# A residual of gathered matrix products: T made one step ahead of its products, fewer turns on TensorE, stores from ScalarE

### What does this kernel compute?

```python
def reference(x, itok, T):            # x (8, 512, 512), itok (8,), T (100, 512, 512), all float32 but itok
    Tb = T[itok - 1]                  # one 512x512 matrix for each batch b
    return x + jnp.einsum('bij,bjk->bik', Tb, x)
```

### What does the change do?

T for pair k+1 is made at step k, one step ahead of its products. TensorE turns units 0, 1 and 2 only; VectorE turns unit 3 and all that follow. Units 0 to 3 are made one by one, ahead of step 1. The loads of T for units 3 to 6 become 64 KB pieces like the later ones; the load of x for batch 1 is issued ahead of the pieces of unit 3. ScalarE cuts x halves in another order in steps 0 and 1 and issues the stores, 512 KB at the end of each step; SyncE issues the loads of T alone, and the last stores. The diff, cut:

```diff
-    BY_PE = [N, N - 1] + [0] * (B - 2)
+    BY_PE = N - 1
...
         def T_pairs(k):
-            return [p for p in {0: [], 1: [2, 3]}.get(k, [k + 2]) if p < PAIRS]
+            return [p for p in [k + 1] if 2 <= p < PAIRS]
         def x_halves(k):
+            return [h for h in {0: [2, 3], 1: []}.get(k, [k + 2]) if h < 2 * B]
+        def copied_halves(k):
             return [h for h in [k + 2] if h < 2 * B]
         def xD_halves(k):
             return [h for h in [k + 1] if 2 <= h < 2 * B]
         def by_pe(U):
-            return U % N < BY_PE[U // N]
+            return U < BY_PE
...
             if b == 0:
-                return {0: (1, 1), 1: (2, 1), 2: (N, 1)}
-            pe = BY_PE[b]
-            return {n: (min(n + 2, pe), 1) for n in range(0, pe, 2)} | {n: (n + 1, G) for n in range(pe, N)}
+                return {0: (1, 1), 1: (3, 1), 3: (N, G)}
+            return {n: (n + 1, G) for n in range(N)}
...
@@ -162,19 +164,16 @@
                 return sp.snap(t, min_val=0, max_val=K - 1)
             t = matrix(itok_row[0:1, 0:1])
-            load_T(sp, t, 0)
+            load_T(sp, t, 0, range(BY_PE))
             load_x(sp, 1)
+            load_T(sp, t, 0, range(BY_PE, N))
             sp.wait_ge(itok_loaded, 16)
             for b in range(1, T_SLOTS):
                 load_T(sp, matrix(itok_sb[0:1, b:b + 1]), b)
-            for b in range(B - 1):
-                if b + T_SLOTS < B:
-                    t = matrix(itok_sb[0:1, b + T_SLOTS:b + T_SLOTS + 1])
-                    wait_turned(sp, (b + 1) * N)
-                    load_T(sp, t, b + T_SLOTS)
-                for n in (2, N):
-                    sp.wait_ge(sum_ready, b * N + n)
-                    store(sp, b, slice(n - 2, n), stored[b % OUT_SLOTS])
+            for b in range(T_SLOTS, B):
+                t = matrix(itok_sb[0:1, b:b + 1])
+                wait_turned(sp, (b - T_SLOTS + 1) * N)
+                load_T(sp, t, b)
             sp.wait_ge(sum_ready, UNITS - 1)
             store(sp, B - 1, slice(N - 2, N - 1), last_stored)
...
-            for k in range(PAIRS):
+            seed(0)
+            cut_T(2)
+            cut_x_half(2)
+            cut_T(3)
+            seed(1)
+            copy_xH_half(2)
+            cut_x_half(3)
+            load_x(act, 2)
+            for k in range(1, PAIRS):
                 b = k // 2
                 seed(2 * k)
-                for U in single_units(k)[:1]:
-                    cut_T(U)
                 for h in x_halves(k):
                     cut_x_half(h)
-                for p in T_pairs(k)[:1]:
+                for p in T_pairs(k):
                     cut_T_pair(p)
-                if k % 2 == 0 and k and b + 2 < B:
+                if k % 2 == 0 and b + 2 < B:
                     if b >= 2:
                         act.wait_ge(sum_ready, (b - 1) * N)
                     load_x(act, b + 2)
                 seed(2 * k + 1)
-                for U in single_units(k)[1:]:
-                    cut_T(U)
-                for h in x_halves(k):
+                for h in copied_halves(k):
                     copy_xH_half(h)
-                for p in T_pairs(k)[1:]:
-                    cut_T_pair(p)
-                if k == 0:
-                    load_x(act, 2)
+                if k < PAIRS - 1:
+                    act.wait_ge(sum_ready, 2 * k)
+                    store(act, (k - 1) // 2, slice(2, N) if k % 2 == 0 else slice(0, 2), stored[(k - 1) // 2 % OUT_SLOTS])
...
-            for k in range(PAIRS):
-                for U in single_units(k)[:1]:
-                    cut_T(U)
+            cut_x_half(2)
+            cut_T(2)
+            cut_x_half(3)
+            cut_T(3)
+            for k in range(1, PAIRS):
                 for h in x_halves(k):
                     cut_x_half(h)
-                for U in single_units(k)[1:]:
-                    cut_T(U)
                 for p in T_pairs(k):
                     cut_T_pair(p)
...
-            for k in range(PAIRS):
-                for p in T_pairs(k)[:1]:
-                    turn_pair(p)
+            turn(3)
+            cut_T(2)
+            cut_T(3)
+            sum_up(0)
+            for k in range(1, PAIRS):
+                for p in T_pairs(k):
+                    turn(2 * p)
+                    turn(2 * p + 1)
                 for h in xD_halves(k):
                     cut_x_half(h)
-                if k:
-                    sum_up(2 * k - 1)
-                for U in single_units(k):
-                    cut_T(U)
-                for p in T_pairs(k)[:1]:
+                sum_up(2 * k - 1)
+                for p in T_pairs(k):
                     cut_T_pair(p)
-                for p in T_pairs(k)[1:]:
-                    turn_pair(p)
                 sum_up(2 * k)
-                for p in T_pairs(k)[1:]:
-                    cut_T_pair(p)
...
-            for k in range(PAIRS):
+            multiply_high(0)
+            turn(1)
+            multiply_low(0)
+            turn(2)
+            multiply_high(1)
+            multiply_low(1)
+            multiply_diff(0)
+            for k in range(1, PAIRS):
                 multiply_high(2 * k)
-                if k == 0:
-                    turn(1)
                 multiply_low(2 * k)
-                for U in single_units(k)[:1]:
-                    turn(U)
-                for p in T_pairs(k)[:1]:
-                    if k != 2:
-                        turn_pair(p)
-                if k:
-                    multiply_diff(2 * k - 1)
-                if k == 2:
-
-                    turn_pair(T_pairs(k)[0])
+                multiply_diff(2 * k - 1)
                 multiply_high(2 * k + 1)
                 multiply_low(2 * k + 1)
-                for U in single_units(k)[1:]:
-                    turn(U)
                 multiply_diff(2 * k)
-                for p in T_pairs(k)[1:]:
-                    turn_pair(p)
             multiply_last_diff(UNITS - 1)
```

More of the change, by code:

```diff
@@ L88, in cond_resid @@
         block = ctx.enter_context(nc.Block())
-        def single_units(k):
-            return [2, 3] if k == 0 else []
         def T_pairs(k):
-            return [p for p in {0: [], 1: [2, 3]}.get(k, [k + 2]) if p < PAIRS]
+            return [p for p in [k + 1] if 2 <= p < PAIRS]
         def x_halves(k):
+            return [h for h in {0: [2, 3], 1: []}.get(k, [k + 2]) if h < 2 * B]
+        def copied_halves(k):
             return [h for h in [k + 2] if h < 2 * B]
@@ L138, in load_x, with load_T @@
             eng.dma_start(x_sb[b % X_SLOTS][:, tiles], x_part[b, :, tiles]).then_inc(x_loaded[b % X_SLOTS], 16)
-        def load_T(eng, t, b):
+        def load_T(eng, t, b, blocks=range(N)):
             s = b % T_SLOTS
             for n, (end, pieces) in T_transfers(b).items():
+                if n not in blocks:
+                    continue
                 if pieces == 1:
@@ L330, in turn @@
                                     ).then_inc(turned_by_dve, 1)
-            def turn_pair(p):
-                for U in (2 * p, 2 * p + 1):
-                    if not by_pe(U):
-                        turn(U)
             def cut_T(U):
@@ L404, in turn @@
                 done.then_inc(turned_by_pe, 1)
-            def turn_pair(p):
-                for U in (2 * p, 2 * p + 1):
-                    if by_pe(U):
-                        turn(U)
             def multiply_high(U):
```

### Where does the old version spend its time?

How to read it: one execution, slowest core, us unless ns; L and a number is a source line. 1 busy time by engine, 2 the same in 40 slices (tenths; PEclk the granted TensorE clock), 3 DMA queues, 4 the chain that set the end, 5 groups by cost and what they waited for, 6 DMA issues and landing times.

```text
span 105.0 us, 1790 instructions
## 1 busy us (share of the span) xinstructions
PE 97.5 (93%) x452; PEld 81.2 (77%) x452; DVE 84.4 (80%) x96; ACT 67.2 (64%) x86; POOL 73.2 (70%) x38
## 2 busy tenths in 40 slices
PE   4958999999699999999999999999999999999960
PEld 4947888888488888888888888888888888888840
DVE  0273764897999999999999999999999999932250
ACT  0955696777468687777777778686868677711110
POOL 2000569996989797989898999989898969830000
PEclk9999999999999999999999999999999999999997
DMA  1999999993599967995599698999896970422064
GB/s 54 335 227 399 409 267 283 311 190 87 152 303 330 360 161 250 327 385 141 201 357 333 221 179 314 190 367 237 337 203 207 414 297 3 200 115 84 0 257 142
DMA packets 19163, 25.27 MB, mean 241 GB/s; under 512 B 2130, under 2 KB 15186, under 8 KB 18258
## 3 DMA queue, kind: packets, MB, share of 16 engines
q1 hardware_dynamic: 17568, 17.18, 54.7%
q10 hardware_dynamic: 1586, 8.00, 22.9%
HBM read 16.78 MB, written 8.39 MB: 240 GB/s over the span
## 4 chain that ended last, share of the span: by engine, by line
PE 81%; DMA 5%; DVE 5%; ACT 2%; issue 2%; SPq 2%; DVEq 0%
PE same L420 26%; PE same L431 26%; PE diff L442 25%; DMA T_sb<-T 5%; PE turned L403 3%; SPq L158 1%; DVE TL L345 1%; DVE turned L328 1%; DVE xD L321 1%; ACT TH_r L218 1%; ACT xH_copy L205 1%; DVE out_sb L380 1%; DVE out_sb L353 1%; PE same L394 1%; SPq L144 0%
## 5 line engine op out<-in xcount | busy, mean ns | idle before, releaser
L291 POOL TENSOR_TENSOR TD_r<-TH_r,TL 128x1024 fp32r<-128x1024 f32 x14 | 33.8, 2413 | 7.0 <-issue 6.1
L420 PE MATMUL same<-xH,TH_r 128*128 128x512 f32 x128 | 34.6, 392 | 0.0
L442 PE MATMUL diff<-xD,TD_r 128*128 128x512 f32 x124 | 33.7, 392 | 0.9 <-DVE xD L321 0.9
L278 POOL TENSOR_TENSOR xL<-x_sb,xH 128x1024 fp32r<-128x1024 f32 x14 | 33.8, 2413 | 1.0
L431 PE MATMUL same<-xL,TL 128*128 128x512 f32 x128 | 34.4, 390 | 0.0
L226 ACT ACTIVATE diff<-same 128x512 f32<-128x512 f32 x31 | 18.0, 582 | 20.2 <-PE same L431 12.9
L431 PEld LDWEIGHTS same<-xL,TL 128*128 128x128 f32 x128 | 24.0, 188 | 5.0
L420 PEld LDWEIGHTS same<-xH,TH_r 128*128 128x128 f32 x128 | 23.8, 188 | 5.1 <-ACT TH_r L211 0.2
L442 PEld LDWEIGHTS diff<-xD,TD_r 128*128 128x128 f32 x124 | 22.9, 188 | 6.1 <-DVE xD L321 1.3
L328 DVE STREAM_TRANSPOSE turned<-T_sb 128x512 f32<-128x512 f32 x25 | 26.6, 1122 | 0.2
L353 DVE TENSOR_TENSOR out_sb<-x_sb,diff 128x512 f32<-128x512 f32 x31 | 21.7, 699 | 6.1 <-PE diff L442 6.1
(11 more groups left out here) (20 smaller groups left out, 19.4 us busy)
## 6 DMA issues: line engine op xcount, KB each, us to landing
out<-out_sb SPq DMA_DIRECT2D x14, 512.0 KB, 4.6
T_sb<-T SPq DMA_DIRECT2D x100, 64.0 KB, 4.1
x_sb<-x ACTq DMA_DIRECT2D x6, 1024.0 KB, 6.6
T_sb<-T SPq DMA_DIRECT2D x2, 512.0 KB, 7.0
x_sb<-x SPq DMA_DIRECT2D x1, 1024.0 KB, 8.5
T_sb<-T SPq DMA_DIRECT2D x3, 256.0 KB, 5.3
x_sb<-x ACTq DMA_DIRECT2D x2, 256.0 KB, 3.4
x_sb<-x ACTq DMA_DIRECT2D x1, 512.0 KB, 4.4
```

The source lines that it names most:

```text
L278: nc.gpsimd.tensor_tensor(half(xL, h), x_sb[b % X_SLOTS][:, i:i + 2], half(xH, h).bitcast(fp32), ALU.subtract).then_inc(xL_ready, 2)
L291: nc.gpsimd.tensor_tensor(TD_r[s][:], TH_r[s][:].bitcast(fp32), TL[s][:].bitcast(fp32), ALU.subtract).then_inc(TD_ready, 2)
L420: nc.tensor.matmul(same[U % 2][:], TH_r[p][:, i, j], xH[s][:, j], start=(j == 0), stop=False)
L442: done = nc.tensor.matmul(diff[U % 2][:], TD_r[p][:, i, j], xD[s][:, j], start=False, stop=(j == N - 1), skip_group_check=True)
```

### How long did it take before?

| | before |
|---|---|
| time, median of 3 runs | 107.26 us (107.07 to 107.99) |
| the profiled execution's own time | 107.73 us |
| its span | 105.0 us |
| TensorE busy with matmuls | 97.5 us (93% of the span) |
| VectorE busy | 84.4 us (80%) |
| GpSimd busy | 73.2 us (70%) |
| ScalarE busy | 67.2 us (64%) |
| HBM traffic | 240 GB/s over the span |
| granted TensorE clock, share of full speed | 0.995 |

### Faster or slower?

Faster: a run takes 2.2% less time than it did.

The changed kernel takes 104.88 us (median of 10 runs, 104.39 to 106.26) against 107.33 us (median of 10 runs, 106.7 to 107.99) for the kernel before: a ratio of 0.978, 95% interval 0.9741 to 0.9819, or 2.45 us less.

A forecast was written before the change was run, and what follows sets the result against it. TensorE and VectorE were both taken as full in the steady part, so the gain lies in the ramp: 1.7 + 0.9 - 0.4 = 2.2 us off 107.26 gives 105.1 us, range 103.9 to 107.3 us.

The forecast's parts named there:

- Four turns give back 1.7 us: In the ramp, TensorE drops its turns of units 3 to 6; two held products back 0.87 us, so four return about 1.7 us.
- The wait of 0.9 us for the cut of x goes: Around 29 us, TensorE's 0.91 us wait in mid-product for VectorE's cut of x was taken as gone.
- New stalls of 0.4 us, for the low cut of T: Before the products of pair 2 or 3, T made one step ahead leaves little slack: a stall of some 0.4 us.
- Sum: 1.7 + 0.9 - 0.4 = 2.2 us: Turns and wait saved, less the new stall: 2.2 us off 107.26 us, giving 105.1 us.
- The steady part keeps its length though VectorE has no room: After the ramp, TensorE and VectorE are both busy 20.00 of 20 us; VectorE's step equals TensorE's, so the length stays.
- VectorE's four further turns fit into the ramp: Between 15 and 30 us, VectorE's four more turns (4.5 us) mostly fit: 3.3 us were idle and pair 3 is turned later.
- the other side: VectorE lacks room for its turns or T lands late; TensorE follows it every step: about 109.2 us; slower by over 1%: 0.14.
- Stores on ScalarE cost nothing: In the steady part, ScalarE is busy 15.16 of 20 us, so moving the stores there should cost nothing.

### Why was the prediction right?

The prediction was 105.1 us (103.9 to 107.3); the kernel takes 104.88 us instead of 107.33 us, a ratio of 0.978 (0.9741 to 0.9819). The main cause is that the ramp, from the products of unit 0 to those of unit 6, is shorter (18.07 us instead of 19.77 us in the traces), so that the steady part begins earlier after the first products; its own length stays the same (69.88 us from there to the last whole difference product, 69.91 us before). Two things shorten the ramp, about equally: TensorE no longer waits for the cut of x in the middle of a product, and it no longer makes four of its seven turns. With TensorE's turns of units 3 to 6 and the whole-row loads of their T put back, and all else as in the changed kernel, the time is 106.13 us, a ratio of 0.9898 (0.9824 to 0.9973): about 1.1 us of the gain are left and 1.25 us are gone.

Point by point:

- *Four turns give back 1.7 us.* The trace of before shows 1.65 us for them between the products, and a little more: the product right behind a turn took 1.02 us to the start of the next one instead of 0.91 us, three times, which the prediction left out and which makes 1.97 us. They do not arrive whole, because VectorE makes them now, and the low cuts behind its turns come later. Net of that the turns are worth 1.25 us by the medians.
- *The wait of 0.9 us for the cut of x goes.* Right, with a little more in it: the difference product of unit 4, which it split, took 2.09 us from its start to the start of the next one (27.29 to 29.38 us) instead of 0.91 us, so 1.18 us. With the shorter lead and TensorE's old turns the ramp went from 19.77 to 18.57 us, which is this amount. The wait went because VectorE, which takes its work in order, no longer has the low cut of pair 3 and the turns of pair 4 in front of that cut: it began at 27.55 us before and begins at 25.63 us now.
- *New stalls of 0.4 us, for the low cut of T.* Too small: the profiled execution lost 0.54 and 0.70 us before the products with the low cuts of units 2 and 4, and 0.25 us more because the product behind each wait took 1.03 us or 1.04 us, 1.49 us in all. The second was foreseen. In the kernel with the stores put back into SyncE's queue, which runs the same program on TensorE and VectorE, it was the only one, 0.61 us (21.08 to 22.60 us, less 0.91 us) and 0.12 us behind it, 0.73 us in all. The first wasn't foreseen: the pieces of T for unit 3, issued after a 1 MB load of x, came 0.66 us after VectorE was ready for them, and the low cut of the unit before it had to wait behind that turn. With the stores put back this wait was absent, and the ramp was 17.31 instead of 18.07 us.
- *Sum: 1.7 + 0.9 - 0.4 = 2.2 us.* With the measured sizes it is 1.97 + 1.18 - 0.73 = 2.42 us for the kernel with the stores put back, whose ramp was 2.46 us shorter than that of before, and 1.97 + 1.18 - 1.49 = 1.66 us for the profiled execution, whose ramp was 1.70 us shorter. So all three terms were too small, and that the errors largely cancel in the sum is luck. Why the medians (2.45 us) lie near the first is only argued: the profiled execution of after has a longer span (103.5 us) than most of its other runs, of which eight of eleven lie at or below 103.2 us.
- *The steady part keeps its length though VectorE has no room.* Right. VectorE is busy 20.00 of 20 us between 40 and 60 us, as before, and TensorE never waits.
- *VectorE's four further turns fit into the ramp.* Right. The prediction gave as a reason that pair 3 is no longer turned that early, and otherwise took the shorter lead as a cost (less slack for the low cut); that reason carries more than it was given, since the shorter lead is what makes room. With VectorE turning units 3 to 6 and ScalarE storing, but T made two steps ahead, the kernel took 110.58 us: VectorE then turned pairs 3 and 4 ahead of the cut of x that TensorE needed, and TensorE waited 3.40 us. That is near the time of the other side that the prediction had named (109.2 us, with TensorE following VectorE in every step), but not by that mechanism: TensorE stood still in the ramp, its clock fell behind the wait, and in the steady part it never waited.
- *Stores on ScalarE cost nothing.* Right: in the kernel before, that move alone gave a ratio of 1.0003 (0.9966 to 1.004). What the prediction did not see is that the changed kernel needs it. With the stores left in SyncE's queue it took 112.15 us, because the first of them stood behind 52 pieces of T at 0.61 us each on average, and VectorE waited 6.60 us for the output tile that it was to free. The Trainium skill, "DMA: Bandwidth & Descriptors", section "Issuing engines are not separate DMA queues", says that issuing from several engines saves only the issue time, which is "usually small relative to the DMA itself". Here the trace differs in what that time is worth: a store's 0.34 us of issue is small, but the 31.55 us of issues ahead of it were not.

The new order of x's cuts on ScalarE and the load of x for batch 1 ahead of unit 3's pieces of T were not tried by themselves. The load was in its new place in the kernel with T two steps ahead too, which was slower; the order of the cuts is part of what is called the shorter lead here. In the trace of before, the cut of x that TensorE waited for stood behind other work of VectorE and not behind ScalarE.

### What carries over to other kernels?

When two engines are both full in the steady part, look for the gain in the ramp: ask what the fuller engine does there for later steps while another one waits for something that is needed now. Preparing an operand further ahead is not free of cost, since in an engine that works in program order the early work stands in front of the urgent work; here one step of lead less, with the order of the cuts that goes with it and the same turns on VectorE, is the difference between 110.58 and 104.88 us. And a load that is cut into more pieces lengthens the queue that issues them, so whatever else stands in that queue, such as a store that frees a buffer, has to move with it.

### What did the runs show of the hardware?

A TensorE wait of 3.40 us, in the kernel that made T two steps ahead with VectorE turning units 3 to 6 and ScalarE storing, cost more than itself. The granted clock was 1.00 up to the end of the wait, and 0.61, 0.50, 0.50 and 0.68 in the four microseconds from 32 us on, then 1.00 again; 0.50 is the lower of its levels, 1.2 GHz of 2.4. In that stretch three products of four matmuls took 1.55, 1.71 and 1.09 us from start to start (32.05, 33.60, 35.31, 36.40 us) instead of 0.91 us, so 1.6 us were lost after the wait was over. The changed kernel with its stores put back into SyncE's queue shows the same after its stall: TensorE stood for 4.1 us more than a product takes (41.87 to 46.87 us), the granted clock was 0.50 from 48 to 52 us, and the four products from 46.87 us took 7.14 us, 0.48 us of them idle, instead of 3.64 us. The waits of 0.38 and 0.47 us in the changed kernel left the clock at 1.00. The Trainium skill, "TensorE: Matmul & The Clock Gate", Part 1, says that the gate has two rates, half and full, and follows how busy the engine has been; the trace agrees, with 0.50 and 1.00.

A 64 KB piece of T held SyncE's queue for longer than the issuing instruction lasts, which is 0.32 us in the median (116 of them in the changed kernel). With the stores put back into that queue, 15 pieces between 8.42 and 15.43 us followed one another at 0.50 us from start to start, and with longer gaps between others the average over 52 pieces was 0.61 us. What fills the rest is not shown.
